# Seven panels instead of four, one transfer per tile of five blocks, an epilogue per block, and a hinted branch in a two-layer graph kernel

### Which function is being tuned?

```python
x = x + L0(relu(layernorm(x)))       # x: 5120 x 64, adj: 5120 x 5120, float32
x = x + L1(relu(layernorm(x)), adj)

def L0(ego, adj, W_u, diag_u, par_u, W_i, diag_i, par_i, ln_gamma, ln_beta):
    u = par_u[0] * par_u[1] * (diag_u[:, None] * ego[:2048] @ W_u) + ego[:2048]
    i = par_i[0] * par_i[1] * (diag_i[:, None] * ego[2048:] @ W_i) + ego[2048:]
    e = jnp.concatenate([u, i], axis=0)
    h = adj @ (adj.T @ e)
    mu, var = jnp.mean(h, axis=-1, keepdims=True), jnp.var(h, axis=-1, keepdims=True)
    return (h - mu) * jax.lax.rsqrt(var + 1e-5) * ln_gamma + ln_beta + ego
```

### What does the change do?

There are seven panels, of 1024 columns four times, then 512, 256 and 256. A unit is five blocks of 128 rows in one transfer, but for the first five blocks of the first panel (2 and 3) and the last five of the last (3 and 2). A ring slot holds 5 blocks of 1024 columns, so in the late panels several units share a slot, and a slot is refilled when all of its units are used. The own rows of the last three panels come at the start of panel 4. The embedding is made in eight parts instead of five. The centring moves ahead, into the product that transposes the edge values. The row sums of all panels but the last are copied and folded during the last panel; at the end the last panel's products are added to them block by block, each with its own square and sum. The check of the greatest entry ends earlier. The branch on the flag carries a hint whose place is at the start of the program.

```diff
 
-PANELS = (2048, 1536, 1024, 512)
+PANELS = (1024, 1024, 1024, 1024, 512, 256, 256)
 PANEL_AT = tuple(sum(PANELS[:n]) for n in range(len(PANELS)))
-CHUNKS_OF = tuple(cols // BANK for cols in PANELS)
-
-
...
+
+CHUNK = (512, 512, 512, 512, 512, 256, 256)
+CHUNKS_OF = tuple(cols // chunk for cols, chunk in zip(PANELS, CHUNK))
+
+
+
+LATE = 4
+LATE_AT = tuple((at - PANEL_AT[LATE]) // P for at in PANEL_AT)
 SLOTS = 5
-PARTS = 5
-PART = NB // PARTS
-
-ROW_SHARE = (0, 2, 2, 2)
+TILE = OB * max(PANELS)
+PARTS = CORES
+PART = OB
+
...
 
-    return [(panel, sum(sizes[:n]), sizes[n]) for panel, sizes in enumerate(TILES) for n in range(len(sizes))]
-
+        out += [(panel, first, OB) for first in range(0, NB, OB)]
+
+    out += [(LATE, 0, OB), (LATE, OB, OB)] + [(panel, 0, OB) for panel in range(LATE + 1, len(PANELS))]
+    out += [(LATE, first, OB) for first in range(2 * OB, NB, OB)]
+    for panel in range(LATE + 1, len(PANELS)):
+        out += [(panel, first, OB) for first in range(OB, NB - OB, OB)]
+        out += [(panel, NB - OB, OB)] if panel < len(PANELS) - 1 else [(panel, NB - OB, 3), (panel, NB - 2, 2)]
     return out
 
 
+def places():
+
+
+    out, fill, at, nth, ends = [], 0, 0, 0, [0]
+    for u, (panel, _, n) in enumerate(UNITS):
+        size = n * PANELS[panel]
+        if at + size > TILE:
+            fill, at, nth = fill + 1, 0, 0
+            ends.append(u)
+        out.append((fill % SLOTS, at, nth, ends[fill - SLOTS + 1] if fill >= SLOTS else 0))
+        at, nth = at + size, nth + 1
+    return out
+
...
-PART_AT = {u: max(0, first + PER) // PART for u, (panel, first, n) in enumerate(UNITS)
-           if panel == 0 and (first == 0 or first % PART == PER and first + PER < NB)}
+EDGE_AT = [(panel, OB) for panel in range(1, len(PANELS))]
+ROWS_AT = {(panel, (2 + j) * OB): (2 * j, 2) for panel in range(1, len(PANELS)) for j in range(PANELS[panel - 1] // P // 2)}
+TOP_AT = (LATE, 5 * OB)
+COPY_ROWS_AT, FOLD_AT = (len(PANELS) - 1, 2 * OB), (len(PANELS) - 1, 4 * OB)
...
+    def load_tile(sp, u):
+        panel, first, n = UNITS[u]
+        slot, _, nth, used = PLACES[u]
+
+        at_least(sp, tile_used, used)
+        slab, b = first // OB, first % OB
+        sp.dma_start(tile(u), o.slab_v[slab][panel][:, b:b + n, :]).then_inc(loaded[nth][slot], 16)
+
+    def sync_stream(sp):
+        for u in range(len(UNITS)):
+            if u < PARTS:
+                sp.dma_start(o.x[:, blocks(u), :], o.x_v[:, blocks(u), :]).then_inc(x_loaded[u], 16)
+            if u == 0:
+                sp.dma_start(o.small[:], i["small"]).then_inc(weights, 16)
+            load_tile(sp, u)
+
+        sp.wait_ge(x1_ready, OB)
+        sp.dma_start(k.out_v, o.rest[:]).then_inc(k.first_stored, 16)
...
+    def scalar_units(act, units):
+        for u in units:
+            panel, first, n = UNITS[u]
+            copy_own(act, u)
+            if u < PARTS:
+                part = u
+                for j, rows in enumerate((PER, PART - PER)):
+
+                    act.wait_ge(ht_done, 2 * part + j + 1)
+                    at_least(act, hw_done, part)
+                    nc.scalar.activation(o.h_t[j][:], k.bank(HT_BANKS[j], rows * P, rows=slice(0, D)), ACT.Copy).then_inc(ht_copied, 1)
+                if 1 <= part < PARTS - 1:
+                    root(act, part + 1)
+            if first + n == NB:
+                copy_edge(act, panel)
+            if (panel, first) == COPY_ROWS_AT:
+
+                act.wait_ge(rows_done, LAST)
+                nc.scalar.activation(o.h2_t[:, 0:ROW_COLS], k.bank(ROW_BANKS[0], ROW_COLS), ACT.Copy).then_inc(h2_out, 1)
+
...
+    def scalar_stream(act):
+        root(act, 0)
+        root(act, 1)
+        scalar_units(act, range(len(UNITS)))
+        for b in range(OB):
+
+            act.wait_ge(h2_done, b + 1)
+            nc.scalar.activation(o.squares[:, b, :], k.bank(H2_BANKS[b], D), ACT.Square, accum_out=o.h2_ssq[:, b:b + 1])\
+              .then_inc(h2_squared, 1)
+        act.wait_ge(h2_squared, OB)
+        nc.scalar.activation(o.h2_sd[:], o.h2_ssq[:], ACT.Sqrt, bias=o.eps[:], scale=1.0 / D).then_inc(h2_root, 1)
+
+    def read_edge(dve, panel):
+        halves, m = CHUNKS_OF[panel], CHUNK[panel] // P
+        by_chunk = o.edge[panel % 2][:, 0:halves * m, :].rearrange("p (h m) d -> p h m d", m=m)
+        turned = k.bank(EDGE_BANK, m * halves * D).rearrange("p (m h d) -> p h m d", h=halves, d=D)
+
+        dve.wait_ge(edge_turned, panel + 1)
+        at_least(dve, rows_done, panel - 1)
+        nc.vector.tensor_copy(by_chunk, turned).then_inc(edge_read, 1)
...
+        norm(0)
+        scale_diag()
+        norm(1)
+        own_rest()
+        for part in range(PARTS):
+            embed(part)
+            if part + 2 < PARTS:
+                norm(part + 2)
+        for panel in range(LATE):
+            greatest(panel)
+            read_edge(dve, panel)
+        greatest(LATE)
+        flag()
+        for panel in range(LATE, LAST):
+            read_edge(dve, panel)
+        ssq, sd, inv, tmp = o.h2_ssq, o.h2_sd, o.h2_inv, o.tmp[:, 0:OB]
+
+        dve.wait_ge(rows_done, LAST)
+        nc.vector.tensor_copy(o.h2_t[:, ROW_COLS:OWN], k.bank(ROW_BANKS[1], ROW_COLS)).then_inc(h2_out, 1)
+        read_edge(dve, LAST)
+        for b in range(OB):
+
+            dve.wait_ge(h2_squared, b + 1)
+            if b == OB - 1:
+                link(nc.vector.tensor_scalar(tmp, ssq[:], 1.0 / D, LN_EPS, ALU.mult, ALU.add))
+                link(nc.vector.reciprocal(inv[:], tmp))
+            link(nc.vector.tensor_tensor(o.centred[:, b, :], k.bank(H2_BANKS[b], D), o.gamma, ALU.mult))
+
+        dve.wait_ge(h2_root, 1)
+        link(nc.vector.tensor_tensor(inv[:], sd[:], inv[:], ALU.mult))
+        link(nc.vector.scalar_tensor_tensor(tmp, inv[:], -0.5, sd[:], ALU.mult, ALU.mult))
+        link(nc.vector.scalar_tensor_tensor(inv[:], tmp, 1.5, inv[:], ALU.add, ALU.mult))
+        for b in range(OB):
+            nc.vector.scalar_tensor_tensor(o.rest[:, b, :], o.centred[:, b, :], inv[:, b:b + 1], o.rest[:, b, :],
...
+    def products(pe, u):
+        panel, first, n = UNITS[u]
+        cols, chunks = CHUNK[panel], CHUNKS_OF[panel]
+        for at in range(n):
+            b = first + at
+            if panel == 0 and b % PART == 0:
+
+                pe.wait_ge(e_ready, b // PART + 1)
+            for q in range(chunks):
+                half = q if chunks == 2 else b % 2
+                done = nc.tensor.matmul(k.bank(PANEL_BANK[panel], cols, rows=slice(D * half, D * half + D)),
+                                        o.emb[:, b, :], tile(u)[:, at, q * cols:(q + 1) * cols],
+                                        start=b == (0 if chunks == 2 else half), stop=True, skip_group_check=True)
+        done.then_inc(tile_used, 1)
+
+    def turn_edge(pe, panel):
+        pe.wait_ge(edge_out, panel + 1)
+        at_least(pe, edge_read, panel)
+        if panel == LATE:
+
+            pe.wait_ge(top_read, 1)
+        for m in range(CHUNK[panel] // P):
+            part = o.wide[panel % 2][:, m * P:(m + 1) * P]
+            if CHUNKS_OF[panel] == 2:
+                done = nc.tensor.matmul(k.bank(EDGE_BANK, P, m * P), part, o.centre2[:].rearrange("p h d -> p (h d)"),
+                                        start=True, stop=True)
+            else:
+                done = nc.tensor.matmul(k.bank(EDGE_BANK, D, m * D), part, o.centre[:], start=True, stop=True)
+        done.then_inc(edge_turned, 1)
+
+    def row_products(pe, panel, first, count):
+
+
+        pe.wait_ge(edge_read, panel + 1)
+        pe.wait_ge(own_copied, groups_before(panel + 1))
+        for j in range(first, first + count, 2):
+            for n, bank in enumerate(ROW_BANKS):
+                for h in range(2):
+                    done = nc.tensor.matmul(k.bank(bank, ROW_COLS, rows=slice(D * h, D * h + D)),
+                                            o.edge[panel % 2][:, j + h, :],
+                                            o.turned[panel][:, j + h, n * ROW_COLS:(n + 1) * ROW_COLS],
+                                            start=panel == 0 and j == 0, stop=True, skip_group_check=True)
+        if first + count == PANELS[panel] // P:
+            done.then_inc(rows_done, 1)
+
+    def fold_rows(pe):
+
+        pe.wait_ge(h2_out, 2)
+        pe.wait_ge(own_copied, groups_before(len(PANELS)))
+        for b in range(OB):
+            nc.tensor.matmul(k.bank(H2_BANKS[b], D), o.h2_t[:, b * P:(b + 1) * P], o.fold[:],
+                             start=True, stop=True, skip_group_check=True)
+
+    def tensor_units(pe, units):
+        for u in units:
+            panel, first, n = UNITS[u]
+            slot, _, nth, _ = PLACES[u]
+
+            pe.wait_ge(loaded[nth][slot], LOADED_AT[u])
+            turn_own(pe, u)
+            if u < PARTS:
+                turn_h(pe, u)
+                if u == 0:
+
+                    pe.wait_ge(weights, 16)
+                    embed_h(pe, u)
+            products(pe, u)
+            if 0 < u < PARTS:
```

(177 more changed lines are left out.)

225 lines of the change are left out of this document (74 added, 151 removed).

### What did one profiled run look like?

The page is one execution under the profiler, slowest core; times in us unless marked ns, Lnnn a source line. Parts: engine busy times, 40 slices in busy tenths (PEclk is TensorE's granted clock), DMA queues, the critical chain, the costliest instruction groups (busy, mean ns, idle before and its releaser), DMA issues.

```text
span 345.5 us, 3035 instructions; the slowest of 8 cores (343.0 to 345.5 us)
## 1 busy us (share of the span) xinstructions
PE 268.5 (78%) x1323; PEld 110.5 (32%) x1323; DVE 68.0 (20%) x102; ACT 39.2 (11%) x75; POOL 1.7 (1%) x11
## 2 busy tenths in 40 slices
PE   0679899968778955979999667747899968689870
PEld 0645534224224211444343112213443312243330
DVE  4388710101003900010800000000160000012012
ACT  1316301001001000414000000003210000030010
POOL 2000000000000000000000000000000000000000
PEclk9969999989988999899999998898999998899995
DMA  7999999999999999999999999999999999999500
GB/s 188 325 332 337 344 331 332 339 332 335 335 341 327 343 328 343 327 343 322 277 323 334 333 329 337 325 348 334 333 338 335 316 338 334 340 335 331 189 0 25
DMA packets 12546, 106.73 MB, mean 309 GB/s; under 512 B 1392, under 2 KB 1648, under 8 KB 5104
## 3 DMA queue, kind: packets, MB, share of 16 engines
q1 hardware_dynamic: 12528, 106.49, 92.8%
HBM read 106.32 MB, written 0.16 MB: 308 GB/s over the span
## 4 chain that ended last, share of the span: by engine, by line
DMA 48%; PE 42%; ACT 4%; DVE 2%; issue 1%; SPq 0%; DVEq 0%; ACTq 0%
DMA own_ring<-slab 48%; PE ps L1894 28%; PE ps L1886 6%; PE ps L1934 5%; ACT own_turned L1716 3%; PE ps L1875 2%; DVE own_edge L1811 1%; ACT own_h_t L1705 1%; PE ps L1924 1%; PE ps L1922 1%; ACT own_wide L1726 0%; PE ps L1977 0%; DVE own_rest L1856 0%; SPq L1664 0%; DVE own_emb L1778 0%
## 5 line engine op out<-in xcount | busy, mean ns | idle before, releaser
L1894 PE MATMUL ps<-own_ring,own_emb 128*64 128x512 f32 x800 | 198.2, 642 | 40.9 <-DMA own_ring<-slab 39.3
L1894 PEld LDWEIGHTS ps<-own_ring,own_emb 128*64 128x64 f32 x800 | 57.9, 146 | 163.3 <-issue 99.2
L1886 PE MATMUL ps<-own_ident,own_ring 128*128 128x128 f32 x200 | 30.3, 298 | 15.9 <-DMA own_ring<-slab 12.1
L1811 DVE COPY own_edge<-ps 128x512 f32<-128x512 f32 (+1 forms) x6 | 3.6, 603 | 156.0 <-PE ps L1922 153.6
L1886 PEld LDWEIGHTS ps<-own_ident,own_ring 128*128 128x128 f32 x200 | 22.9, 149 | 28.1 <-issue 16.4
L1716 ACT ACTIVATE own_turned<-ps 128x512 f32<-128x512 f32 x50 | 27.5, 596 | 37.1 <-PE ps L1886 37.0
L1798 DVE TENSOR_REDUCE own_greatest<-own_turned 128x1 f32<-128x10240 f32 (+3 forms) x4 | 27.3, 6817 | 17.2 <-ACT own_turned L1716 17.2
L1934 PE MATMUL ps<-own_turned,own_edge 128*64 128x320 f32 x160 | 25.0, 435 | 2.7 <-DVE own_edge L1811 2.7
L1726 ACT ACTIVATE own_wide<-ps 128x512 f32<-128x512 f32 x6 | 3.4, 596 | 176.6 <-PE ps L1894 176.6
L1776 DVE TENSOR_TENSOR own_h<-ps,own_small 128x512 f32<-128x512 f32 x5 | 3.5, 692 | 67.9 <-PE ps L1875 67.8
L1934 PEld LDWEIGHTS ps<-own_turned,own_edge 128*64 128x64 f32 x160 | 11.1, 137 | 17.2 <-issue 8.6
(11 more groups left out here) (43 smaller groups left out, 33.0 us busy)
## 6 DMA issues: line engine op xcount, KB each, us to landing
own_ring<-slab SPq DMA_DIRECT2D x19, 2048.0 KB, 22.9
own_ring<-slab SPq DMA_DIRECT2D x20, 1536.0 KB, 19.5
own_ring<-slab SPq DMA_DIRECT2D x17, 1024.0 KB, 21.4
own_ring<-slab SPq DMA_DIRECT2D x10, 768.0 KB, 16.9
own_ring<-slab SPq DMA_DIRECT2D x8, 512.0 KB, 16.7
own_ring<-slab SPq DMA_DIRECT2D x2, 1280.0 KB, 15.8
own_x<-x_turned SPq DMA_DIRECT2D x5, 256.0 KB, 12.8
own_ring<-slab SPq DMA_DIRECT2D x4, 256.0 KB, 18.5
```

Source lines behind the costliest of these rows:

```text
L1811: nc.vector.tensor_copy(by_chunk, turned).then_inc(edge_read, 1)
L1886: done = nc.tensor.transpose(k.bank(TURN_BANKS[n % 2], P, m * P), tile(u)[:, at, c:c + P], o.ident[:])
L1894: return nc.tensor.matmul(k.bank(PANEL_BANKS[panel][q // 2], rows=slice(D * half, D * half + D)), o.emb[:, b, :], tile(u)[:, at, q * BANK: ...
```

### What were the times without the change?

| | value |
|---|---|
| time, median of 3 | 348.36 us |
| time of the profiled execution | 347.29 us |
| its span (slowest of 8 cores) | 345.5 us |
| spans of the 8 cores | 343.0 to 345.5 us |
| PE busy | 268.5 us, 78% |
| DVE, ACT busy | 68.0 us, 39.2 us |
| HBM read | 106.32 MB |
| transfer queue of the data | 12,528 packets, 92.8% of 16 engines |
| chain that ended last | DMA 48%, PE 42%, ACT 4%, DVE 2% |

### What was expected?

The prediction took the reading of adj to bound the kernel, with a tail behind it. From 348.4 us it took off 2 (last products), 3.8 (epilogue), 1.3 (hint) and 1.5 (rate), giving 339.8 us, range 335.5 to 344.5.

### Faster or slower?

Change in run time: -1.4%.

The changed kernel takes 342.96 us (median of 10 runs, 341.32 to 345.69) against 347.88 us for the kernel before, measured beside it (10 runs). The ratio is 0.9855, 95% interval 0.9825 to 0.9886: 4.9 us faster, inside the forecast range of 335.5 to 344.5 us, but 3.2 us above the 339.8 us that was forecast. The profiled execution took 345.0 us, 2 us more than the median; its slowest core, core 1, has a span of 343.2 us. The other seven are at 339.1 to 342.3 us.

What follows compares the result with a forecast made beforehand.

Steps and rivals of the forecast that it cites:

- The reading sets the end: Whole kernel: transfer engines always busy through the middle at 328 to 335 GB/s, TensorE has slack; end is reading plus tail.
- Less work behind the last data: Products after the bulk of reading ends at 324.2 us: smaller last units leave about 1 us of work, 2 us off.
- The epilogue: From 329.3 to 339.6 us: 20 small instructions and shorter copies leave about 6.5 of 10.3 us, 3.8 us off.
- The hint on the branch: At the kernel's end: a late fetch near 345 us is code behind the branch; the hint saves 1.3 us.
- The rate: Reading of adj: long rows in one transfer per unit may hold 335 GB/s, up to 4 us; 1.5 us counted.
- The strongest case against the change: Reading of adj: short late rows or whole-slot freeing lower the rate 3.5%, adding 11 us, to 352.5; chance of slower 0.04.

### Why was the prediction right in direction and range, and its gain too large by 3.7 us?

**What made the 4.9 us.** The new end, a last panel of 256 columns whose products are added to the row sums block by block, makes about two thirds, the new reading about one third. With six panels and the old epilogue, so that of the change the reading, the embedding in eight parts and the centring moved ahead were left, the kernel took 340.13 us against 341.67 (1.5 us; the ratio on record, 0.9946, makes it 1.9). The full change has 0.9855, so the end is worth the other 0.9%, 3.2 us; in the traces the stretch from the copy of the last product to the last output block fell from 10.3 to 7.2 us in the mean of the cores, 3.1 us.

**The reading sets the end: right.** The prediction said that the transfer engines are busy all the time and TensorE has slack, so that the time is the end of the reading plus a tail. In both kernels the DMA share is 1.00 through the middle, and the gain came from the tail and the rate.

**Less work behind the last data, 2 us: this step failed.** The prediction took the stretch from the end of the bulk of the reading, 324.2 us, to the end of the products, 329.3, for work of which finer last units would hide 2 us. Its own rows did not allow that much: from the end of the trickle at 327.5 to 329.3 it is 1.8 us, of which it left about 1. Measured from the last landing signal only 1.4 us of work stood there before, in the mean of the cores, and 1.3 stand there after; on the slowest core it went from 1.85 to 0.94. The wait is for the landing: a transfer lands when the last of its sixteen shares has, and in the changed kernel the first and the sixteenth signal of the last transfer are 5.5 us apart, 3.8 before. The rates of the last slices show it, 277, 250, 211, 101, 58, 15 GB/s. On the slowest core the last three units land at 327.05, 328.02 and 328.66 us, and their 20 products run back to back. That the sixteen finish independently and that all must be in is also what the Trainium skill says, in "DMA: Bandwidth & Descriptors", section "Why a DMA increments its semaphore by 16 and not by 1"; the trace agrees, with these 5.5 us. Why the shares lie further apart in the changed kernel is open: more bytes in flight (5 slots of 20 KB per partition and not 16) is a guess, and was not tried. It is not a fixed amount either: the changed kernel without its hint, which reads in the same way, has 4.7 us in the mean, on the chip where the kernel before takes 341.67 us.

**The epilogue, 3.8 us: right, somewhat too large.** The prediction left 6.5 of the 10.3 us between the copy of the last product and the last output block. The stretch is 7.2 us in the mean and 7.6 on the slowest core, so it gave 3.1 and 2.65 us. Where the clock holds until the products are done it is 6.74 us, 0.2 more than forecast. The rest of the miss is the 20 small products, put at 2.7 us with no word of the clock. They take 2.46 us at 2.4 GHz, here on the slowest core of the kernel with the wide transfers cut in two:

```profile
324.93 2.46 PE ps L2003 x20
```

On five of the eight cores of the changed kernel the clock fell before they were done, and the stretch is 7.2 to 7.7 us. On the slowest the products take 3.34 us; its granted clock is 0.86 in the window from 331 to 333 us and 0.50 in the next:

```profile
331.00:333.00 2.00, 1.92 (x15) 1.92 (x15) 0.48 (x3) 0.89 (x6) 0.00 (x0) 0.86 0.00 0
333.00:335.00 2.00, 1.41 (x7) 1.22 (x6) 0.58 (x3) 0.89 (x6) 0.00 (x0) 0.50 0.00 0
```

How near this epilogue is to a loss can be seen where the last panel has 512 columns: 40 such products in place of 20, and the stretch is 9.8 us on four cores but 12.2 to 13.6 on the other four, whose clock fell. That kernel took 341.75 us against 341.67, while the old epilogue on the same panels took 340.13. The narrow panel and the block by block epilogue pay together: with seven panels the old epilogue has a ratio of 0.9921, the new one 0.9855.

**The hint on the branch, 1.3 us: this step failed both ways.** It gave nothing, and it had more to give. That code is fetched behind the branch was read rightly, but not how long the branch holds up an engine, nor that the slowest of five engines counts. Before, each engine goes on 3.5 to 4.1 us after it reached the branch. In the changed kernel four go on within 0.6 us and SyncE after 3.5, so the barrier at which they meet comes as late as ever: 6.1 us from the last output block to the end against 6.0 before. Without the hint the kernel took 337.4 us against 341.67, ratio 0.9866, the same within the intervals. Where SyncE's program had 31 or 32 instructions more, through cut transfers of adj or of x, SyncE too went on after 0.5 us and that part was 2.6 us on all eight cores, 3.5 us less. With the transfers of adj cut, that made the fastest kernel of all, 334.89 us against 341.67, ratio 0.979; with those of x cut, slower reading at the start took it back (339.73 against 342.91, ratio 0.9901). The Trainium skill says in "Runtime: NRT & Kernel Launch", section "Instruction fetch mechanics", that a taken branch to code outside the current window of pages makes the engine fetch before it can go on; the trace agrees that code is fetched there, and the engines stand for 3.5 us and more. The bytes alone do not fill that time: in the kernel before, the packets of code that follow the branch start between 342.0 and 342.5 us, and no other starts until 345.5, while the engines go on at 344.6 to 345.2:

```profile
GB/s 51 0 0 0 0 0 0 0 197 0 131 66 0 0 0 0 0 0 0 0 0 0 0 0 0 0 0 0 0 0 0 0 0 0 0 0 66 131 197 0
```

That is the rate from 341 to 346 us in slices of 0.125 us. What SyncE needs for the hint to work is not settled. Two longer programs for it, made longer in different ways, went on in 0.5 us, and all the shorter ones did not; the longer program without a hint was not tried.

**The rate, 1.5 us: right in size.** The mean of the cores from 20 to 300 us rose from 332.9 to 334.6 GB/s, 0.5% of 320 us of reading or 1.6 us. The slower first 60 us took half of it back, so that in this pair of executions the last landing came only 0.8 us earlier. On the chip where the kernel before takes 341.67 us, cutting the wide transfers into rows of 12 and 8 KB in place of 20 lowered the rate and put the last landing 1.9 us later, one execution of each compared. The strongest case against the change, a rate 3.5% lower, did not come.

The misses add up: 2 us for the work behind the data, of which 0.1 came, 1.3 for the hint, of which nothing came, 0.7 of the epilogue, together 3.9 us. The forecast gain was 8.6 us and the measured one 4.9, a shortfall of 3.7 us. The time itself is 3.2 us above the forecast, as the kernel before took 347.88 us beside the changed one and not the 348.4 from which the forecast was reckoned.

### What carries over to other kernels?

Count the work behind the last data from the landing of the last transfer, not from the time at which the rate falls: here smaller last transfers gained 0.1 us in the mean of the cores. Price a chain of small products that follows stops at half the clock as well. The shorter it is, the less a fall can cost: up to 1.0 us with 20 products, up to 3.8 us with 40. After giving a branch a hint, look at the time from the branch to the next instruction on each engine: one engine that the hint misses takes the whole gain. Here a longer program for that engine brought it back, but what was added to the program had its own price.

### What did the runs show of the hardware that was not expected?

- With the hint an engine went on some 0.5 us after the branch, and without it after 3.1 to 4.2 us (slowest cores of the kernel before and of the changed kernel without the hint). On SyncE that held only in the kernels whose SyncE program was longer by 31 or 32 instructions, on all eight cores alike.
- Reading 1.3 MB of x at the start in 40 transfers with rows of 256 bytes, and not in 8 with rows of 1,280, cost 3.8 us of reading by 60 us, part of it after 20 us (322 against 335 GB/s).
- The granted clock fell to 1.2 GHz inside a running chain of 128x64 products, on four of eight cores in the kernel with 40 of them and on five of eight in the changed kernel with 20.
- The same kernel before took 341.67 us on one chip and 342.91 us on another, and 347.88 us beside the changed kernel, on a chip that is not on record. The ratios of the changed kernel and of its copy without the hint, 0.9855 and 0.9866, agree although one comes from the 347.88 and the other from the 341.67.
